# Attention and routed feed-forward on one core: projection tiles in column strips, row loads dealt between stores, last batch in quarters

### What does this kernel compute?

```python
def _L0_attn_ref(x, W_down, tokeys, toqueries, tovalues, W_unify, b_unify):
    h, s = (16, 16)
    scale = s ** (-0.25)
    xd = (x @ W_down).reshape(b, t, h, s)
    keys = jnp.einsum('bthk,hik->bthi', xd, tokeys) * scale
    queries = jnp.einsum('bthk,hik->bthi', xd, toqueries) * scale
    values = jnp.einsum('bthk,hik->bthi', xd, tovalues)
    attn = jax.nn.softmax(jnp.einsum('bqhs,bkhs->bhqk', queries, keys), axis=-1)
    out = jnp.einsum('bhqk,bkhs->bqhs', attn, values).reshape(b, t, e)
    return out @ W_unify + b_unify

def _L0_ffn_ref(x, mix_kernel, W1, b1, W2, b2, Wo1, bo1, Wo2, bo2, gamma, beta):
    x_mixed = _mix(x, mix_kernel)            # three neighbouring tokens
    h = jnp.einsum('bsd,pdm->bspm', x_mixed, W1) + b1          # 9 paths of 64
    stacked_paths = jnp.einsum('bspm,pmd->bspd', h, W2) + b2
    scores = jnp.tanh(x_mixed @ Wo1 + bo1) @ Wo2 + bo2
    weights = jax.nn.one_hot(jnp.argmax(scores, axis=-1), P)
    collapsed = jnp.einsum('bspd,bsp->bsd', stacked_paths, weights)
    return _layernorm(x + collapsed, gamma, beta)

x = x + _layernorm(_L0_attn_ref(_layernorm(x), ...))
x = x + _layernorm(_L0_ffn_ref(_layernorm(x), ...))
```

### What was edited?

The two matmuls of an early tile, 128 columns of weights each, become eight of 32 columns. The twelve row loads of the first group, which stood together after the stores of the second batch, are dealt out between the stores of five chunks. The last batch ends in quarters of two token tiles, in an order of its own over VectorE, ScalarE and GpSimd, and is stored in quarters.

```diff
-        def row_loads(eng, n, g, done, shift):
+        def row_loads(eng, n, g, done, shift, pairs=range(len(PART_PAIRS))):
...
-            for r, (qp, kp) in enumerate(PART_PAIRS):
+            for r in pairs:
+                qp, kp = PART_PAIRS[r]
...
+        def by_quarter(q):
+            return HALVES * (B - 1) + q + 1
...
-            store_parts(0)
-            store_parts(1)
-            for c in range(CHUNKS):
-                sp.wait_ge(parts_stored[c], 16 * 2 * PARTS)
-            row_loads(sp, 0, 0, rows_loaded[0], False)
-            with sp.Fori(2, B) as b:
-                store_parts(b)
+            fetched = {(1, 0): range(0, 1), (1, 1): range(1, 2), (2, 0): range(2, 4), (2, 1): range(4, 5),
+                       (3, 0): range(5, 6)}
+            for b in range(B):
                 for c in range(CHUNKS):
+                    store_parts(b, c)
+                    if (b, c) == (1, 0):
+                        for k in range(CHUNKS):
+                            sp.wait_ge(parts_stored[k], 16 * 2 * PARTS)
+                    if (b, c) in fetched:
+                        row_loads(sp, 0, 0, rows_loaded[0], False, fetched[b, c])
             row_loads(sp, 0, 1, rows_loaded[1], False)
...
+            for q in range(QUARTERS):
+                if q == 0:
+                    sp.wait_ge(res_ready, by_quarter(q))
+                else:
+                    sp.wait_ge(last_quarter, q)
+                sp.dma_start(out_d[B - 1, :, quarter(q), :], res[:, quarter(q), :]).then_inc(stored[q // 2], 16)
...
             for b in range(B):
                 sequence(b, b == 0, b == B - 1, b < B - 2)
-            half_root(ln_t, B - 1, 1)
-            half_root(ln_v, B - 1, 1)
-            residual(B - 1, 1)
+            quarter_shift(0)
+            quarter_shift(1)
+            quarter_beta(0)
+            quarter_shift(2)
+            quarter_beta(1)
+            inverse_root(ln_v, HALVES * (B - 1), quarter(0))
+            inverse_root(ln_t, HALVES * (B - 1) + 3, quarter(3))
+            inverse_root(ln_v, HALVES * (B - 1) + 1, quarter(1))
+            quarter_residual(0)
+            inverse_root(ln_v, HALVES * (B - 1) + 2, slice(2 * QT, 4 * QT))
...
-            last_norm(B - 1, 1)
...
+            for q in range(3):
+                quarter_norm(q)
+            for q in range(3):
+                quarter_result(q)
...
+            def quarter_stats(ln, q, sign=1.0, n=None):
+                statistics(ln, HALVES * (B - 1) + q, n or quarter(q), lambda t: tsb[:, t, :], sign=sign,
+                           taken=HALVES * (B - 1))
+
+            def added(q):
+                second_residual(B - 1, q, False)
+                dve.wait_ge(ffn_read, 4 * (B - 1) + q + 1)
+                quarter_stats(ln_t, q, 1.0 if q == QUARTERS - 1 else -1.0)
...
+            def quarter_sum(q):
+
+                if q < QUARTERS - 1:
+                    dve.wait_ge(w_ready, by_quarter(q))
+                part_ = res[:, quarter(q), :]
+                at = TILES * (B - 1) + q * QT
+                dve.tensor_tensor(part_, part_, xall[:, at:at + QT, :], ALU.add).then_inc(last_quarter, 1)
+
+            def ends_in_quarters(b):
+
+
+                added(0)
+                added(1)
+                quarter_gamma(0)
+                added(2)
+                dve.wait_ge(beta_done, by_quarter(0))
+                quarter_stats(ln_v, 0)
+                quarter_gamma(1)
+                added(3)
+                quarter_gamma(2)
+                dve.wait_ge(gamma_done, by_quarter(2))
+                part_ = tsb[:, quarter(2), :]
+                link(dve.tensor_tensor(part_, part_, bet[:, :, :].broadcast_to([P, QT, E]), ALU.add))
+                quarter_shift(0)
+                dve.wait_ge(beta_done, by_quarter(1))
+                quarter_stats(ln_v, 1)
+                dve.wait_ge(ln_t.rstd_ready, by_quarter(3))
+                for t in range(3 * QT, 4 * QT):
+                    ins = dve.scalar_tensor_tensor(tsb[:, t, :], tsb[:, t, :], ln_t.mean[:, t:t + 1], gam[:, 0, :],
+                                                   ALU.subtract, ALU.mult)
...
+                half = slice(2 * QT, 4 * QT)
+                quarter_stats(ln_v, 2, n=half)
+                quarter_shift(1)
+                quarter_sum(1)
+                quarter_shift(2, n=half)
...
+                for t in range(3 * QT, 4 * QT):
+                    ins = dve.tensor_scalar(res[:, t, :], tsb[:, t, :], ln_v.rstd[:, t:t + 1], shift_v[:, t:t + 1],
+                                            ALU.mult, ALU.add)
+                link(ins)
+                quarter_sum(2)
+                quarter_sum(3)
...
                 for u in range(U):
-                    ins = pe.matmul(bank(6 + c)[:, 0:E], comb[:, U * b + u, t * P:(t + 1) * P], wvu[:, u, :],
-                                    start=u == 0, stop=u == U - 1)
+                    for strip in range(0, P, 32):
+                        ins = pe.matmul(bank(6 + c)[strip:strip + 32, 0:E],
+                                        comb[:, U * b + u, t * P + strip:t * P + strip + 32], wvu[:, u, :],
+                                        start=u == 0, stop=u == U - 1)
                 ins.then_inc(y_done, 1)
```

More of the change, by code:

```diff
@@ L43 @@
 HALVES, HT = 2, TILES // 2
+QUARTERS, QT = 4, TILES // 4
 TILES_BEHIND = {4: 2, 5: 1, 6: 2, 7: 1, 8: 2, 9: 2, 10: 1, 11: 2, 12: 1, 13: 2}
@@ L279, in build @@
         w_ready = sem("w_ready")
+        last_quarter = sem("last_quarter")
         res_ready = sem("res_ready")
@@ L303, in row_loads, with quarter @@
                               shift_d[bass.ds(n, 1), g].rearrange("n j r t -> (n r) j t")).then_inc(done, 16)
+        def by_quarter(q):
+            return HALVES * (B - 1) + q + 1
+        def quarter(q):
+            return slice(q * QT, (q + 1) * QT)
         def hm_count(b, m):
@@ L327, in _, with store_parts @@
                          zeros[:, :]).then_inc(shift_zeroed, 16)
-            def store_parts(b):
-                for c in range(CHUNKS):
[L332 to L337, removed]
-            store_parts(0)
-            store_parts(1)
-            for c in range(CHUNKS):
-                sp.wait_ge(parts_stored[c], 16 * 2 * PARTS)
-            row_loads(sp, 0, 0, rows_loaded[0], False)
-            with sp.Fori(2, B) as b:
-                store_parts(b)
+            def store_parts(b, c):
+                sp.wait_ge(l_ready, CHUNKS * b + c + 1)
+                for w in range(2):
+                    for r in range(PARTS):
+                        sp.dma_start(
+                            qk_d[w, r, bass.ds(U * b, U), :, c * CHUNK:(c + 1) * CHUNK].rearrange("u d t -> d u t"),
+                            parts[c][:, w * PARTS + r, :, :]).then_inc(parts_stored[c], 16)
+            fetched = {(1, 0): range(0, 1), (1, 1): range(1, 2), (2, 0): range(2, 4), (2, 1): range(4, 5),
+                       (3, 0): range(5, 6)}
+            for b in range(B):
+                for c in range(CHUNKS):
+                    store_parts(b, c)
[4 more added lines that the diff above has]
+                        row_loads(sp, 0, 0, rows_loaded[0], False, fetched[b, c])
             row_loads(sp, 0, 1, rows_loaded[1], False)
@@ L415, in _ @@
                         between[k]()
-            with sp.Fori(0, B) as b:
+            with sp.Fori(0, B - 1) as b:
                 for h in range(HALVES):
@@ L422, in _ @@
                                  res[:, h * HT:(h + 1) * HT, :]).then_inc(stored[h], 16)
+            for q in range(QUARTERS):
[4 more added lines that the diff above has]
+                sp.dma_start(out_d[B - 1, :, quarter(q), :], res[:, quarter(q), :]).then_inc(stored[q // 2], 16)
             for h in range(HALVES):
-                sp.wait_ge(stored[h], 16 * (B + 1))
+                sp.wait_ge(stored[h], 16 * (B + 2))
         @block.gpsimd
@@ L579, in sequence @@
                     residual(b - 1, 1)
-                half_root(ln_t, b, 0)
                 if not last:
+                    half_root(ln_t, b, 0)
                     layer_shift(b, 0)
@@ L585, in sequence, with quarter_shift, quarter_beta, quarter_residual @@
                     inverse_root(ln_r, b + 2, every)
-                if last:
-                    half_root(ln_v, b, 0)
-                    residual(b, 0)
+            def quarter_shift(q):
+                inverse_root(ln_t, HALVES * (B - 1) + q, quarter(q))
+                pool.wait_ge(ln_t.rstd_ready, by_quarter(q))
+                pool.tensor_tensor(shift_t[:, quarter(q)], ln_t.mean[:, quarter(q)], ln_t.rstd[:, quarter(q)],
+                                   ALU.mult).then_inc(shift_t_ready, 1)
+            def quarter_beta(q):
+                pool.wait_ge(gamma_done, by_quarter(q))
+                part_ = tsb[:, quarter(q), :]
+                pool.tensor_tensor(part_, part_, bet[:, :, :].broadcast_to([P, QT, E]), ALU.add).then_inc(beta_done, 1)
+            def quarter_residual(q):
```

(75 more changed lines are left out.)

### Where does the old version spend its time?

How to read it: one execution, slowest core, us unless ns; L and a number is a source line. 1 busy time by engine, 2 the same in 40 slices (tenths; PEclk the granted TensorE clock), 3 DMA queues, 4 the chain that set the end, 5 groups by cost and what they waited for, 6 DMA issues and landing times.

```text
span 828.6 us, 17754 instructions
## 1 busy us (share of the span) xinstructions
PE 741.6 (90%) x7200; PEld 343.8 (41%) x7200; DVE 308.3 (37%) x710; ACT 627.7 (76%) x803; POOL 137.9 (17%) x146
## 2 busy tenths in 40 slices
PE   3887489999999999999999999999999987999870
PEld 2444233333333333333333333333374845656360
DVE  6798611011011011103041011034164679575774
ACT  3777389999999999999999998989835463553411
POOL 6344230000000000001000000000100334441333
PEclk9999789999999999999999999999999998999995
DMA  4549484276357256236336336240000000001011
GB/s 147 179 153 215 165 148 65 22 99 77 64 53 91 37 56 79 39 42 78 43 39 78 42 39 78 35 46 2 2 0 1 1 1 26 26 1 51 2 51 51
DMA packets 43953, 50.20 MB, mean 61 GB/s; under 512 B 9333, under 2 KB 31294, under 8 KB 43878
## 3 DMA queue, kind: packets, MB, share of 16 engines
q1 hardware_dynamic: 42470, 48.55, 34.3%
q10 hardware_dynamic: 1408, 0.57, 0.3%
HBM read 31.93 MB, written 17.17 MB: 59 GB/s over the span
## 4 chain that ended last, share of the span: by engine, by line
PE 69%; DVE 14%; issue 6%; ACT 5%; DMA 2%; POOL 1%; SPq 1%; DVEq 0%; POOLq 0%; ACTq 0%
PE psum L1376 26%; PE psum L1357 25%; PE psum L1510 5%; PE psum L1483 3%; ACT region L677 3%; DVE region L1063 2%; PE psum L1456 2%; PE psum L1391 2%; DMA qk_parts<-comb 2%; PE psum L1281 2%; DVE comb L858 1%; DVE ln_v_stats L808 1%; DVE amax L863 1%; DVE vall L1098 1%; PE psum L1433 1%
## 5 line engine op out<-in xcount | busy, mean ns | idle before, releaser
L677 ACT ACTIVATE region<-psum 128x1024 f32<-128x1024 f32 x512 | 471.6, 1119 | 25.7 <-PE psum L1357 25.7
L1357 PE MATMUL psum<-region 99*32 99x512 bf16 x4096 | 273.4, 381 | 9.2 <-issue 8.9
L1376 PE MATMUL psum<-region 128*32 128x512 f32 x2048 | 271.9, 598 | 2.2 <-ACT region L677 1.0
L1357 PEld LDWEIGHTS psum<-region 99*32 99x32 bf16 x4096 | 118.4, 96 | 215.4 <-issue 151.9
L972 DVE STREAM_TRANSPOSE region<-psum 128x512 f32<-128x512 f32 x32 | 22.9, 717 | 400.5 <-PE psum L1376 400.4
L1376 PEld LDWEIGHTS psum<-region 128*32 128x32 f32 x2048 | 55.5, 109 | 86.5 <-ACT region L677 55.6
L515 POOL COPY region<-vall 128x512 f32<-128x512 f32 x16 | 11.8, 741 | 394.4 <-PE psum L1376 394.4
L1510 PE MATMUL psum<-w,vall 128*128 128x256 f32 x320 | 70.9, 380 | 0.0
L1483 PE MATMUL psum<-region,w 128*128 128x512 f32 x128 | 61.5, 603 | 5.3 <-DVE vall L1098 5.3
L1510 PEld LDWEIGHTS psum<-w,vall 128*128 128x128 f32 x320 | 60.6, 190 | 10.6 <-issue 2.4
L758 ACT ACTIVATE region<-region,shift_v,ln_v_rstd 128x256 f32<-128x256 f32 x32 | 16.6, 590 | 56.1 <-DVE shift_v L1147 56.1
(11 more groups left out here) (150 smaller groups left out, 627.3 us busy)
## 6 DMA issues: line engine op xcount, KB each, us to landing
region<-qk_parts SPq DMA_DIRECT2D x192, 128.0 KB
qk_parts<-comb SPq DMA_DIRECT2D x48, 256.0 KB, 3.2
xall<-in_L_attn_x SPq DMA_DIRECT2D x8, 512.0 KB, 4.0
out<-region SPq DMA_DIRECT2D x8, 512.0 KB, 3.0
w<-in_L_ffn_W SPq DMA_DIRECT2D x1, 512.0 KB
w<-in_L_ffn_W SPq DMA_DIRECT2D x2, 256.0 KB
shift_parts<-zeros SPq DMA_DIRECT2D x1, 384.0 KB, 2.4
region<-shift_parts SPq DMA_DIRECT2D x14, 24.0 KB
```

The lines of the kernel that those rows point to most:

```text
L677: act.activation(probs[:, s % PROBS, :], bank(2 * SLOT[s], 2), ACT.Exp, scale=SCALE).then_inc(exp_done, 1)
L1357: ins = pe.matmul(bank(2 * SLOT[s] + c)[strip:strip + 32, :], krows[g][0:ROWS, j, kt * P + strip:kt * P + strip + 32], qrows[g][0:ROWS, j, ...
L1376: ins = pe.matmul(bank(6 + c)[j * 32:(j + 1) * 32, :], vst[g][:, kt, j, :], probs[:, (m * JH + j) % PROBS, c * CHUNK:(c + 1) * CHUNK], sta ...
```

### How long did it take before?

| what | value |
|---|---|
| median of 3 runs | 826.81 us (824.47 to 828.55) |
| profiled execution's own time | 830.5 us |
| its span in the trace | 828.6 us |
| TensorE busy | 741.6 us, 90% |
| ScalarE busy | 627.7 us, 76% |
| VectorE busy | 308.3 us, 37% |
| GpSimd busy | 137.9 us, 17% |
| chain of waits, lines L1376 and L1357 (attention) | 26% and 25% of the span |
| piece of the chain at 74.18 us: store of parts landing | 10.19 us |
| early tiles L1391, matmul records | 64, 379 ns median |

### Faster or slower?

Faster: a run takes 2.5% less time than it did.

The changed kernel takes 806.12 us (median of 4 runs, 805.34 to 806.91) against 826.66 us before (4 runs, 824.47 to 828.55): ratio 0.9752, 95% interval 0.9726 to 0.9779, so 20.5 us less. The profiled execution after took 806.56 us with a span of 804.8 us. The two spans differ by 23.8 us, 3.3 us more than the medians, because the profiled execution of before (830.5 us) was above its median.

The account below looks back on a forecast made before the run. Three stages bound differently: a store wait in the front, nearly balanced TensorE and ScalarE in attention, VectorE's chain in the tail. 7.6 + 4 + 4 = 15.6 us, taken as 14.5, gave 812.3 us, range 806 to 819.

Parts of the forecast that it names:

- The front: Before the first scores: ScalarE's 4.64 us store wait vanishes and TensorE keeps its high clock; 4.6 + 3.0 = 7.6 us.
- The term for the clock: In the front: the next eight L1281 matmuls, 6.72 us where eight took 3.70, stay at high clock; 3.0 us.
- The strips: In attention: each early tile loses its 0.32 us gap, 5.1 us over 16 tiles, counted as 4 as ScalarE hides some.
- the rival that would have made the kernel slower by 36 us: In attention: strips not overlapping stream 3.4 us per tile, 36 us more, near 851 us; chance of slower 0.03.
- The tail: After the last outer matmul: quarters fill VectorE's waits for GpSimd, additions end near 821, 4 us earlier; last store half as large.
- The discount: On the whole sum: 15.6 us cut to 14.5 for partial overlaps.

### Why was the prediction right, and which terms it mis-sized?

The change takes 20.5 us off 826.66 us (ratio 0.9752, 0.9726 to 0.9779). The forecast was 14.5 us off, 812.3 us, with a range of 806 to 819. The direction was right; the time, 806.12 us, lies 0.12 us inside the lower end of the range, which is luck and not a right sum. The cause is three gains in three stretches of the kernel. Alone, the strips of 32 columns gave 7.8 us, the row loads dealt out between the stores 5.5 us, and the last batch in quarters 7.0 us: 20.3 us by the medians. Each of these has an interval of 2 to 3 us to either side. The traces size the mechanisms more closely: 6 to 7.5 us in the front, 5.2 us for the gaps around the tiles, 5.3 us in the tail. By them 2.5 to 4 of the 20.5 us are left (an estimate), which fits the stalls of TensorE told below.

**The front: forecast 7.6 us, right in mechanism, 6 to 7.5 us in size.** The claim was that ScalarE's wait of 4.64 us for a store, which sat behind twelve row loads in the DMA queue, would vanish, and that TensorE would then not fall to its lower clock. In the changed kernel ScalarE waits 0.30 us at that place, for TensorE, and the eight matmuls behind it take 3.70 instead of 6.72 us; the first scores start 7.5 us earlier. A kernel that unrolled the same loop and left the loads together kept a wait of 4.77 us and took 827.48 us against 827.62, so the order in the queue is the cause. The term for the clock (3.0 us) is the highest that was seen: over the five profiles with the loads together the eight matmuls took 5.34 to 6.72 us, and with the loads dealt out 3.70 in all three. Counted from the start of the seventh chunk's projections, which both orders reach alike, the first scores came 30.6 to 31.9 us later with the loads together and 24.4 to 24.9 us later with the loads dealt out. The loads dealt out alone took 5.5 us off (4.3 to 9.3 by the interval). The granted clock in 84.5 to 92 us was 0.66 of full speed before; in the changed kernel it was 1.00 from 80 to 92 us. The kernel before lost it while TensorE stood idle for 5.74 us.

```profile
84.50:92.00 7.50, 4.42 (x5) 1.83 (x6) 6.81 (x6) 3.61 (x7) 3.20 (x4) 0.66 0.46 161
```

This row of before has the stretch, the busy times of the engines and, third from the end, the granted clock: a mix of the levels of 1.2 and 2.4 GHz.

**The strips: forecast 4 us; the step that failed.** The forecast had the size of the gap right, 0.32 us a tile and 5.1 us for sixteen, and then cut it to 4 because ScalarE would hide some. Nothing was hidden: the sixteen tiles, with the calls just before them, take 32.75 us instead of 37.9, and the stage from the first to the last scores is shorter by these 5.2 us and more. It fell by 9.0 us in the profiles. The forecast had no term for the other 3.9 us.

- The gaps, 5.2 us. From the products call to the next scores a tile cost 2.04 us in one piece, 1.99 us in strips of 64 columns and 1.73 us in strips of 32, the width of its neighbours. So the gap stays with either width that is not the neighbours'; were it the one 128-column weight load that is too long to hide, strips of 64, whose load takes 137 ns instead of 190, would have lost at least half of it and not 0.05 us. The Trainium skill, in "TensorEngine Tiling (Array Packing)", section Key Properties, says that "Changing tiling mode (not just tile) drains the TensorE"; with that, this trace agrees, with 0.32 us for the two changes around a tile.
- Stalls on issue, 3.9 us in this pair. All four profiled kernels with whole 128-column tiles had one to three stalls of TensorE in the middle of a scores call, 1.1 to 3.5 us together, where the program has no wait; none of the four with strips had any. With whole tiles and no stall the stage would take 479.4 + 5.2 = 484.6 us (an estimate); the four took 486.3 to 489.4 us, so the stalls and what follows them cost some 2 to 5 us. The seven larger ones stand at two matmuls of the program, the same two in every kernel. TensorE goes on 410.8 us after the first scores in the kernel before, 411.5 with the loads alone and 411.5 unrolled; and again at 442.8, 443.7 and 443.5 us, where the one stall with the tail alone is too (440.7).

What the stalls wait for can be read from the same traces. Packets of 16 KB come through a DMA queue that the profile names "instruction" (q8): 57 in the kernel before, 59 in the changed one, which has more matmuls. All eight stalls (the seven, and one of 0.2 us with the loads alone) end 1.2 to 1.5 us after such a packet has landed, and in all eight this packet had started 18.0 to 20.2 us after the one before it. In the four kernels with strips no packet came more than 17.6 us after the last, and in the four with whole tiles none that came within 17.9 us was followed by a stall. In the kernel before, the packet of the first stall starts at 514.1 us. In the 17 us ahead of it there is no instruction packet, and from 502 us on twelve row loads of the next heads keep the DMA engines busy:

```profile
q1 hardware_dynamic: 950, 1.57, 75.5%
...
region<-qk_parts SPq DMA_DIRECT2D x12, 128.0 KB
```

These are the queues and issues from 497 to 514 us; this is the instruction packet in 514 to 516 us:

```profile
q8 instruction: 1, 0.02, 5.7%
```

So TensorE stood for instructions that came late, at the time of a burst of row loads. That these packets are TensorE's, and that the burst held them back, are inferences from this order in time. The strips add 96 matmuls (strips of 64 add 32) and so move the packets against the bursts; that this is why the stalls left is not tested, and no run added matmuls or moved the loads for their own sake. How often the stalls come in timed runs is not known either. Strips of 64, without a stall in their profile, would gain 0.8 us on the gaps and 3.9 on the stalls if the profile of before were typical; they were timed 1.7 us faster (1.3 to 4.1). The profiled execution of before, at 830.5 us, was 3.8 us above its median.

That strips might not overlap in the array, the rival that would have made the kernel slower by 36 us, fell: sixteen records of a tile took 1.05 us.

**The tail: forecast 4 us, mechanism right, somewhat too small.** The claim was that VectorE's chain of statistics, roots and scaling sets the end, and that quarters fill its waits. From the last outer matmul to the last addition it took 17.6 us instead of 22.4 (the forecast had come to 18.4), and the smaller last store gave 0.4 us more: 26.0 to 20.7 us, 5.3 us. These two rows, of before and of the changed kernel, show VectorE's part; the busy columns are TensorE, its weight loads, VectorE, ScalarE and GpSimd:

```profile
802.60:825.10 22.50, 0.03 (x1) 0.00 (x0) 12.61 (x46) 4.15 (x8) 7.70 (x5) 0.60 0.07 24
```

```profile
784.10:801.70 17.60, 0.01 (x1) 0.00 (x0) 14.58 (x55) 4.37 (x8) 6.61 (x8) 0.57 0.09 30
```

VectorE was busy for 14.58 of 17.6 us against 12.61 of 22.5: more work, in fewer waits. The last half before had started its statistics 5.1 us after the last outer matmul; the last quarter now starts its own 2.2 us after it. The tail alone took 7.0 us off in timed runs (4.7 to 9.0 by the interval), which holds the 5.3 us; these runs do not resolve the 1.7 us between them.

**The 2.0 us between attention and the tail are the clock's, and need no part of the change.** Eight matmuls ahead of the last batch took 5.40 us in the profile of before and 3.70 in that of the changed kernel, at the lower and the higher clock, behind the same idle time of 2.0 us; the other 0.3 us are the same eight matmuls one batch earlier (6.31 against 6.04 us). Over eight profiles they took 5.40 us in four and 3.70 in four. The unrolled kernel with its loads together, as fast as before, had 3.70, and so had the strips and loads without the quarters. Both profiles with the quarters had 3.70 too, which is too few to rule out that the quarters bear on it. What decides it from run to run is not settled.

**The discount had no ground.** The forecast took 1.1 us off the sum for partial overlaps. The parts lie in stretches that follow one another, and alone they add up to 20.3 us by the medians and 22 by the ratios, against 20.5 together. The noise of these sums is larger than 1.1 us, so no overlap is seen, and a small one is not excluded.

### What carries over to other kernels?

Where matmuls of another width stand between narrow strips, cut them to the same width if the strips overlap in the array: here it was worth 0.32 us for each insertion, and strips of twice the neighbours' width won 0.05 us of it. In a queue shared by stores that free a buffer and loads that are needed later, give each store only as many loads ahead of it as the buffer's user can wait for; count the clock that TensorE loses behind the wait as well. Before a difference between two profiles is given to the change, list the stalls on issue and the clock of the short stages in each: here they made up some 6 of the 23.8 us between the two. Where a stall on issue has no semaphore, look in the DMA queues for the engine's own instructions just ahead of it.

### What did the runs show of the hardware that was not expected?

TensorE's larger stalls on issue, 1.07 to 1.93 us each, came at the same two matmuls of the program in four kernels and vanished when a few matmuls were split. Each ended 1.2 to 1.5 us after a late 16 KB packet of instructions had landed. In the profile of before they were worth 3.9 us, nearly as much as the 5.2 us of the gaps.

A GpSimd operation with two inputs in SBUF holds up small VectorE operations. In the kernel before:

```profile
789.36 2.35 POOL L543 TENSOR_TENSOR region<-region,xall 128x1024 f32<-128x1024 f32 x1
789.42 2.31 DVE L1146 SCALAR_TENSOR_TENSOR shift_v<-ln_v_mean,ln_v_rstd 128x4 f32<-128x4 f32 x1 [0.50 <-POOL ln_v_rstd L468]
```

The same operation on 4 columns takes 0.16 us elsewhere; here it ends with the GpSimd addition. In the changed kernel this is seen again, where two operations that scale one quarter last 1.89 us beside a GpSimd addition of 1.51:

```profile
792.27 1.89 DVE L1247 SCALAR_TENSOR_TENSOR region<-region,ln_t_rstd,bet 128x256 f32<-128x256 f32 x2
792.37 1.51 POOL L621 TENSOR_TENSOR region<-region,xall 128x512 f32<-128x512 f32 x1
```

Two operations of the same shape just before (L1243) take 0.88 us. The Trainium skill, in "GPSIMD Engine Reference", section Specifications, says that GpSimd shares its SBUF interfaces with VectorE, with contention for VectorE instructions that have two SBUF inputs; these rows agree, while statistics at 776.52 us, with one input, kept their 0.75 us beside a GpSimd addition that ran from 775.76 to 778.11. No run took the GpSimd additions away, so what they cost the tail stays open.
